# An attention block on one core: products with v by pairs of key tiles, whole-bank fp32 units, and wide work in a row-score bank

### What does this kernel compute?

```python
# x: (16, 512, 256) fp32; 16 heads of 16
x = x + attn(layernorm(x))      # q, k, v = xn @ w + b; rotary on q and k;
                                # softmax(q k^T / 4) @ v; @ wo + bo
x = x + ffn(layernorm(x))       # int8 quantisation by row (lhs) and column (rhs), product, rescale
```

### What was edited?

Products with v are issued in odd slots only, for two key tiles in a row. The units of q, k, v and wo fill the whole bank, two units per kind and batch, and stand in even slots at one position, between the second and third transposed-score matmul. The transposition of x and the ffn leave `shared` and use the bank pair `scores[1]` in an odd slot, ahead of the products; the row scores of that slot wait until the pair is emptied, by ScalarE and VectorE (x) or VectorE (ffn). The turned xq is moved by VectorE in one copy, no longer by ScalarE in two. ScalarE takes both halves of a rounded part in one place. Some offsets move by a slot or two. Helpers for a loop form are dropped, with the same unrolled slots issued.

```diff
-    [("xT", 0, -24, A), ("xT", 1, -24, E)]
-    + [("q", n, -21 + n // 2, (A, E)[n % 2]) for n in range(4)]
-    + [("k", n, -19 + n, E) for n in range(4)]
-    + [("v", n, -12 + n, E) for n in range(3)] + [("v", 3, -9, A)]
+    [("q", n, -24 + 2 * n, A) for n in range(2)]
+    + [("k", n, -20 + 2 * n, A) for n in range(2)]
+    + [("v", n, -12 + 2 * n, A) for n in range(2)]
     + [("maxT", g, 4 * g - 3, A) for g in range(QUADS)]
-    + [("wo", n, *at) for n, at in enumerate(((33, E), (34, E), (35, A), (35, E)))]
-    + [("xqT", 0, 41, C)]
-    + [("ffn", 0, 42, A), ("ffn", 1, 42, E)]
+    + [("wo", n, 32 + 2 * n, A) for n in range(2)]
+    + [("xqT", 0, 40, E)]
...
 # TensorE
+            def wide(s):
+                b = batch_at(s, TURN_X)
+                if b is not None:
+                    wait(pe, rowmax_done, rows_before(s))
+                    wait(pe, ln1_done, b + 1)
+                    wait(pe, ffn_moved, sum(place(c, FFN) < s for c in range(B)))
+                    for k in range(KT):
+                        for t in range(TT):
+                            last = nc.tensor.transpose(scores[1][:, k, t * P:(t + 1) * P], xn[:, t, k * P:(k + 1) * P], ident[:, :])
+                        last.then_inc(xT_full, 1)
+                b = batch_at(s, FFN)
+                if b is not None:
+                    wait(pe, rowmax_done, rows_before(s))
+                    wait(pe, shared_free, filled("xqT", 0, b))
+                    for n in range(TT):
+                        for k in range(KT):
+                            last = nc.tensor.matmul(scores[1][:, n // 2, n % 2 * D:(n % 2 + 1) * D], xqT[:, k, n * P:(n + 1) * P],
+                                                    rhs_q[:, k, :], start=(k == 0), stop=(k == KT - 1))
+                        if n % 2:
+                            last.then_inc(ffn_full, 1)
...
+                for kt in (2 * pair, 2 * pair + 1):
+                    for j in range(4):
+                        h = 4 * g + j
+                        last = nc.tensor.matmul(y_acc[LANE * j:LANE * j + VW, :], v_ones[:, b % 2, kt, h, :],
+                                                probs[:, h % 8, kt, :], start=(kt == 0), stop=(kt == TT - 1))
...
-                transposed_scores(s, r, 0)
-                row_scores(s, r, 0)
-                transposed_scores(s, r, 1)
-                products_with_v(s, r, False)
-                unit(s, r, A)
-                transposed_scores(s, r, 2)
-                row_scores(s, r, 1)
-                products_with_v(s, r, True)
-                unit(s, r, C)
-                transposed_scores(s, r, 3)
-                unit(s, r, E)
+                transposed_scores(s, 0)
+                row_scores(s, 0)
+                transposed_scores(s, 1)
+                wide(s)
+                products_with_v(s)
+                if s % 2 == 0:
+                    unit(s, A)
+                transposed_scores(s, 2)
+                row_scores(s, 1)
+                if s % 2:
+                    unit(s, A)
+                unit(s, C)
+                transposed_scores(s, 3)
+                unit(s, E)
...
 # ScalarE
-                unit(s, r, A)
-                take_parts(s, r, 0)
-                exp(s, r, 2)
-                unit(s, r, C)
-                take_parts(s, r, 1)
-                exp(s, r, 3)
-                rest_of_xqT(s, r)
-                unit(s, r, E)
+                move_xT(s)
+                take_parts(s, 0)
+                take_parts(s, 1)
+                exp(s, 2)
+                exp(s, 3)
+                unit(s, A)
+                unit(s, C)
+                unit(s, E)
```

More of the change, by code:

```diff
@@ L95, in place @@
     return 16 * b + offset
[L98 to L123, removed]
@@ L126, in at_batch @@
[L126 to L149, removed]
@@ L152, in wait_all @@
[L152 to L174, removed]
@@ L177, in quad_step, with unit_table, filled @@
-def quad_step(slot):
-    g, kt = divmod((slot - 4) % 16, 4)
-    return g, kt, 4 * g + 4 + kt
+def unit_table():
+    table = {}
+    for b in range(B):
+        for name, n, offset, pos in UNITS:
+            assert (place(b, offset), pos) not in table
+            table[place(b, offset), pos] = name, n, b
+    return table
+UNIT_AT = unit_table()
+ORDER = {UNIT_AT[key]: count for count, key in enumerate(sorted(UNIT_AT))}
+def filled(name, n, b):
+    return ORDER[name, n, b] + 1 if b >= 0 else 0
@@ L183, in build, with batch_at, wait, pair_of_slot @@
+def batch_at(slot, offset):
+    return next((b for b in range(B) if place(b, offset) == slot), None)
+def wait(eng, sem, value):
+    if value > 0:
+        eng.wait_ge(sem, value)
+def pair_of_slot(slot):
+    g, rest = divmod((slot - 4) % 16, 4)
+    return (g, rest // 2, 4 * g + 4 + rest) if rest % 2 else None
+def rows_before(slot):
+    return min(2 * (slot - ROWMAX), 2 * H * B)
 def build(nc, x, wq, bq, wk, bk, wv, bv, wo, bo, rhs, cos, sin, recips, out):
@@ L416, in slot @@
                     sp.dma_start(target, ffn_rows(b)[:, :, :]).then_inc(stored, 16)
-            slots(sp, slot)
+            for s in range(FIRST, END):
+                slot(s)
             sp.wait_ge(stored, 16 * B)
@@ L446, in normalise, with slot @@
                 last.then_inc(done, 1)
-            def slot(s, r):
-                if r is None and s == BIAS_SLOT:
+            def slot(s):
+                if s == BIAS_SLOT:
                     pool.wait_ge(bias_loaded, BIASES)
@@ L527, in _, with unit @@
             nc.scalar.activation(table_scratch, neg_half[:, :], ACT.Exp)
-            def unit(s, r, pos):
-                found = unit_at(s, r, pos)
-                if found is None or found[0] not in ("xT", "q", "k", "maxT", "xqT"):
+            def unit(s, pos):
+                found = UNIT_AT.get((s, pos))
+                if found is None or found[0] not in ("q", "k", "maxT"):
                     return
                 name, n, b = found
-                wait(act, shared_full, b, filled(name, n))
-                if name == "xT":
-                    nc.scalar.copy(xnT[:, n, :], shared[:, :]).then_inc(shared_free, 1)
-                elif name in "qk":
+                wait(act, shared_full, filled(name, n, b))
+                if name in "qk":
@@ L545, in unit @@
                 elif name == "maxT":
[L547 removed]
+                    wait(act, maxrow_loaded, 16 * MROWS * (4 * b + n))
                     nc.scalar.mul(maxparts[:, 0, :], shared[0:4 * TT, 0:P], -1.0).then_inc(max_rounded, 1)
[L549 to L556 removed]
@@ L558, in exp, with move_xT @@
-            def exp(s, r, kt):
+            def move_xT(s):
+                b = batch_at(s, TURN_X)
+                if b is not None:
+                    wait(act, xT_full, KT * b + 1)
+                    nc.scalar.copy(xnT[:, 0, :], scores[1][:, 0, :]).then_inc(xT_first_moved, 1)
+            def exp(s, kt):
                 h = s % H
-                b = batch_at(s, r, h)
+                b = batch_at(s, h)
                 if b is None:
                     return
-                wait(act, scoresT_full, b, lambda c: 64 * c + TT * h + kt + 1)
+                wait(act, scoresT_full, 64 * b + TT * h + kt + 1)
@@ L685, in row_maxima @@
-            def row_maxima(s, r, pair):
+                        wait(dve, pv_done, 4 * (b - 1))
+                    for u in range(2):
+                        last = nc.vector.tensor_tensor(
+                            v_ones[:, b % 2, 2 * n + u, :, 0:HD],
+                            shared[:, u * D:(u + 1) * D].rearrange("p (h d) -> p h d", d=HD),
+                            bv_all[:, :].rearrange("p (h d) -> p h d", d=HD), ALU.add)
+                    last.then_inc(shared_free, 1)
+                elif name == "wo":
+                    wait(dve, res_bias, b + 1)
+                    part = residual(b)[:, 2 * n:2 * n + 2, :].rearrange("p n d -> p (n d)")
+                    nc.vector.tensor_tensor(part, shared[:, :], part, ALU.add).then_inc(shared_free, 1)
+                elif name == "xqT":
+                    nc.vector.tensor_copy(xqT[:, :, :], shared[:, :].bitcast(BF16).rearrange("p (k t) -> p k t", k=KT)).then_inc(shared_free, 1)
@@ new lines, in move_wide @@
+            def move_wide(s):
+                b = batch_at(s, TURN_X)
+                if b is not None:
+                    wait(dve, xT_full, KT * (b + 1))
+                    nc.vector.tensor_copy(xnT[:, 1, :], scores[1][:, 1, :]).then_inc(xT_second_moved, 1)
+                b = batch_at(s, FFN)
+                if b is not None:
+                    for n in range(TT):
+                        if n % 2 == 0:
+                            wait(dve, ffn_full, 2 * b + n // 2 + 1)
+                        last = nc.vector.scalar_tensor_tensor(
+                            out=ffn_rows(b)[:, n, :], in0=scores[1][:, n // 2, n % 2 * D:(n % 2 + 1) * D],
+                            scalar=f_scale[:, n:n + 1], in1=rhs_scale[:, :], op0=ALU.mult, op1=ALU.mult)
```

(101 more changed lines are left out.)

284 lines of the change are left out of this document (132 added, 152 removed).

### What did one profiled run look like?

How to read it: one execution, slowest core, us unless ns; L and a number is a source line. 1 busy time by engine, 2 the same in 40 slices (tenths; PEclk the granted TensorE clock), 3 DMA queues, 4 the chain that set the end, 5 groups by cost and what they waited for, 6 DMA issues and landing times.

```text
span 1163.8 us, 16530 instructions
## 1 busy us (share of the span) xinstructions
PE 1057.3 (91%) x5578; PEld 446.4 (38%) x5578; DVE 837.5 (72%) x1143; ACT 765.7 (66%) x1474; POOL 633.7 (54%) x681
## 2 busy tenths in 40 slices
PE   4488999999999999999999999999999999999732
PEld 2242434444444444444344444444444444423211
DVE  2457677877878787887878777778878787788332
ACT  1216787767777777767777777777677777777600
POOL 3726262757567564657576575646575665521243
PEclk9998999999999999999999999999999999999965
DMA  3302124232334333342424343332424242320220
GB/s 110 103 24 95 34 83 102 68 99 66 114 71 128 75 107 89 89 111 54 110 57 124 74 125 79 101 93 77 93 71 117 60 129 57 115 70 21 57 64 18
DMA packets 95381, 97.09 MB, mean 83 GB/s; under 512 B 15554, under 2 KB 90946, under 8 KB 95298
## 3 DMA queue, kind: packets, MB, share of 16 engines
q1 hardware_dynamic: 93346, 94.47, 29.7%
q10 hardware_dynamic: 1952, 1.58, 0.5%
HBM read 27.27 MB, written 8.91 MB: 31 GB/s over the span
## 4 chain that ended last, share of the span: by engine, by line
PE 76%; DVE 11%; ACT 5%; issue 4%; POOL 2%; DMA 1%; POOLq 0%; SPq 0%; ACTq 0%; DVEq 0%
PE y_acc L897 19%; PE scoresT L864 17%; PE scores L879 15%; PE shared L850 13%; PE shared L841 10%; DVE rowmax L697 5%; ACT probs L567 4%; DVE f_amax L762 1%; DVE f L679 1%; PE shared L824 1%; PE shared L834 1%; ACT xqT L551 1%; DVE y_recip L750 1%; PE shared L828 1%; DMA yT<-recips 0%
## 5 line engine op out<-in xcount | busy, mean ns | idle before, releaser
L697 DVE TENSOR_REDUCE rowmax<-scores 128x2 f32<-128x1024 f32 x512 | 618.6, 1219 | 146.5 <-PE scores L879 144.6
L567 ACT ACTIVATE probs<-scoresT 128x512 f32<-128x512 f32 x1024 | 597.9, 601 | 171.2 <-PE scoresT L864 157.8
L864 PE MATMUL scoresT<-q_stack,k_stack 98*128 98x512 bf16 x1024 | 387.7, 383 | 18.6 <-ACT probs L567 14.4
L879 PE MATMUL scores<-k_stack,q_stack 96*128 96x512 bf16 x1024 | 308.6, 383 | 2.9 <-DVE rowmax L697 2.7
L897 PE MATMUL y_acc<-probs,v_ones 128*17 128x512 f32 x2048 | 270.3, 600 | 1.7 <-ACT y_quad L596 1.7
L864 PEld LDWEIGHTS scoresT<-q_stack,k_stack 98*128 98x128 bf16 x1024 | 97.7, 97 | 238.1 <-ACT probs L567 171.9
L879 PEld LDWEIGHTS scores<-k_stack,q_stack 96*128 96x128 bf16 x1024 | 100.7, 99 | 100.3 <-DVE rowmax L697 7.7
L543 ACT ACTIVATE qk<-shared,bqk 128x256 f32<-128x256 f32 x128 | 61.0, 477 | 73.6 <-PE shared L841 73.6
L497 POOL TENSOR_TENSOR parts<-qk,cos_sb 128x512 f32<-128x512 f32 x32 | 47.9, 1496 | 97.4 <-ACT qk L543 97.4
L459 POOL TENSOR_TENSOR parts<-qk,parts 128x1024 bf16<-128x1024 f32 x32 | 68.2, 2132 | 52.5 <-ACT parts L581 52.5
L500 POOL TENSOR_TENSOR parts<-qk,sin_sb 128x512 f32<-128x512 f32 x32 | 41.0, 1281 | 102.4 <-ACT qk L543 102.4
(11 more groups left out here) (80 smaller groups left out, 900.7 us busy)
## 6 DMA issues: line engine op xcount, KB each, us to landing
q_stack<-parts SPq DMA_DIRECT2D x192, 128.0 KB
k_stack<-parts SPq DMA_DIRECT2D x192, 128.0 KB
xn<-in_L_attn_x_dram SPq DMA_DIRECT2D x17, 512.0 KB, 8.0
y_raw<-y_quad SPq DMA_DIRECT2D x128, 64.0 KB
yT<-recips SPq DMA_DIRECT2D x32, 256.0 KB
x<-in_L_attn_x_dram SPq DMA_DIRECT2D x15, 512.0 KB, 4.2
out_dram<-f SPq DMA_DIRECT2D x15, 512.0 KB, 5.2
q_stack<-maxparts SPq DMA_DIRECT2D x128, 4.0 KB, 1.7
```

The source lines that it names most:

```text
L567: nc.scalar.activation(probs[:, h % 8, kt, :], scoresT[kt % 2][:, :], ACT.Exp, scale=SCALE).then_inc(exp_done, 1)
L697: nc.vector.tensor_reduce(rowmax[:, g % 2, col:col + 2], scores[pair][:, :, :], AX.X, ALU.max).then_inc(rowmax_done, 1)
L864: nc.tensor.matmul(scoresT[kt % 2][:, :], k_stack[:, parity(b), h, kt * P:(kt + 1) * P], q_stack[:, parity(b), h, :], start=True, stop=Tru ...
L879: last = nc.tensor.matmul(scores[pair][:, u, :], q_stack[0:ROWS, parity(b), h, qt * P:(qt + 1) * P], k_stack[0:ROWS, parity(b), h, :], sta ...
```

### How long did it take before?

| | |
|---|---|
| median of 3 runs | 1165.26 us (1162.59 to 1165.58) |
| profiled execution, its own time | 1165.82 us |
| its span | 1163.8 us |
| PE matmul busy | 1057.3 us (91%) |
| VectorE busy | 837.5 us (72%) |
| ScalarE busy | 765.7 us (66%) |
| GpSimd busy | 633.7 us (54%) |
| granted TensorE clock, mean | 0.975 |

### Faster or slower?

Slower: a run takes 3.3% more time than it did.

The changed kernel takes 1204.2 us (median of 4 runs, 1198.0 to 1206.6) against 1165.0 us before: ratio 1.033, 95% interval 1.029 to 1.038. It is 39 us slower.

What follows compares the result with a forecast made beforehand. TensorE was taken to bound the steady stretch, by queued work plus waits; +4.3 - 2.1 - 1 = +1.2 us per batch, about 19 us over sixteen, less some 5 in the last, gave 1178 us, range 1145 to 1200.

Steps and rivals of the forecast that it cites:

- 1 us for the ffn that waits for VectorE's copy: In the ffn: it waits for VectorE to copy the turned xq, about 1 us per batch.
- the 4.3: First term of the net sum per batch, +4.3 us, written without a breakdown, ahead of -2.1 and -1.
- 5 less at the end: Last batch: output units stop waiting for VectorE between quarters, some 5 us less.
- Pairing saves: Products with v: eight of sixteen groups per batch disappear, 1.6 us, plus half a microsecond from units no longer behind products.
- Merging the fp32 units gives nothing: fp32 units on TensorE: merging them gives next to nothing, since a unit already costs its columns.
- The burst costs time: Four exponentials hang on eight short matmuls: 0.3 us in nearly every slot, 4.8 us per batch against perhaps 1.5 before.
- The single shared bank's hand-offs go, 2 us per batch: At the single shared bank: about 2 us of handshakes per batch go away.

### Why the size was wrong, and the direction right by luck

**The main cause.** TensorE has the same work and waits longer for the engines that empty its banks. From the first to the last exponential the kernel grew by 55.3 us (1009.8 to 1065.1, 3.5 us per batch); a shorter head (11.2 us) and tail (4.2 us) hide part of it, and 39 us remain. In the steady stretch the granted clock reads 1.00 in both kernels, and the closest matmuls stand 0.215 us apart in both, so the clock is not the cause. The waits are of two kinds. Bursts: all heavy work of a slot stands in one place, so the four exponentials of a slot hang on eight short matmuls. With exponentials of half the width in both kernels the distance between them fell from 39 to 18.5 us, so some 20 us hang on how long the exponentials take, part of it through ScalarE's later moves of q. Hand-offs: banks and buffers come free later than their next user wants them. Moving the turned maxima earlier on ScalarE alone gave 6.5 us, letting store and load wait until the reciprocals' spread was used gave 12.7 us, and both with the turning of xq in another slot gave 26.6 us (1204.2 to 1177.6). The 20.5 us of the one kind and the 26.6 us of the other add up to more than 39, so they overlap; neither kind alone explains the result. Both follow from the new order in the queues: work that stood spread between the short matmuls now stands in one place, and moves that emptied a bank between two exponentials now stand behind the last.

**The sum was added up wrongly.** Its terms were 4.8 us of bursts against 1.5 before, 1 us for the ffn that waits for VectorE's copy, 2.1 us saved by pairing and 2 us of hand-offs saved at the shared bank. They make +3.3 + 1 - 2.1 - 2 = +0.2 us per batch. The prediction wrote +4.3 - 2.1 - 1 = +1.2, which counts the ffn's wait twice: once inside the 4.3 and once more by taking off 1 us instead of 2. By its own terms the forecast would have been 3 us more over sixteen batches and 5 less at the end, so about 1163 us, a hair faster than before. That it said slower is luck; the measured +3.5 us per batch lie far from either.

**Pairing saves: right, about the right size.** The prediction took 1.6 us per batch from eight fewer switches and half a microsecond from units no longer behind products. The paired group costs 1.85 us where two single ones cost 1.96, and the 0.1 us in front is paid once; over a batch the excess around products fell from 3.7 to 1.9 us. With pairing alone undone the kernel took 24.5 us more and a steady batch 2.3 us more (70.4 against 68.0), part of which is cover lost for the emptying of other banks. The Trainium skill, page "TensorEngine Tiling (Array Packing)", section "Key Properties", says that a change of tiling mode drains TensorE. The trace agrees in kind: the products, which use four column groups, cost 0.2 us beyond their columns each time they stand between full-width matmuls, and a fp32 unit of full width costs only 0.02 (0.87 us against 2 x 0.427).

**Merging the fp32 units gives nothing: right.** 1.73 us for a whole bank, 0.87 for half; behind all units together a batch has 0.5 us of excess, before 0.8.

**The burst costs time: right in kind, too large.** The prediction put 0.3 us on each of sixteen slots, 4.8 us against 1.5 before, so 3.3 us more. The distances in front of transposed scores, behind scores, grew from 1.5 to 3.5 us, by 2.0. In the changed kernel a burst lasts 1.81 us against the 1.49 of its columns only where products stand ahead of it; behind a unit it lasts 1.73, and in the four slots per batch with turned maxima the small transposition splits it and 0.2 us remain. So this term was too large by 1.3 us, which worked against the errors below.

**The single shared bank's hand-offs go, 2 us per batch: the step that failed.** It is the term that took 2 us of waits for the shared bank off every batch. There were not 2 us to save: by the distances between starts all waits in front of units, of x's turning and of the ffn made 1.0 us in the kernel before. The prediction counted the units that leave `shared` and not who empties the bank for those that stay. ScalarE now moves q and the maxima behind its fourth exponential, where the maxima and half of q's units had been moved ahead of the third, and VectorE's part of the maxima's move stands behind a row maximum. So waits in front of units, of x's turning and of the ffn rose from 1.0 to 3.1 us per batch. The sign was wrong: +2 instead of -1 with the 1 us allowed for the ffn. The ffn itself, which the prediction let wait 1 us per batch for VectorE's copy, waits hardly at all: it starts 0.38 us behind the transposed score ahead of it, of which 0.21 are that score's columns.

**Left out: the transfers.** The prediction put them at nothing. The store moved one slot forward and the spread of the reciprocals left later, so 1 MB of other transfers followed it directly. VectorE waited 1.4 us per batch for it, in front of row maxima, and TensorE up to 1.1 us for those. With the store and the load held back until the spread was used the kernel took 1191.5 us instead of 1204.2.

**Left out: the head.** It is 11.2 us shorter, which the prediction had not in its sum. The first batch has nothing to hide a hand-off behind: eight units of q and k with a return to ScalarE after each took 21.2 us before (16.72 to 37.88), and four take 14.5 us after (17.26 to 31.80). Timeline of TensorE, idle before and releaser in brackets, the kernel before and then the changed one:

```profile
16.72 2.05 PE L841 MATMUL shared<-xnT,wq_sb 128*128 128x256 f32 x4 [0.77 <-ACT xnT L537]
...
37.88 1.12 PE L801 MATMUL shared<-ident,probs 128*128 128x128 f32 x4 [0.56 <-ACT qk L543]
```

```profile
17.26 3.75 PE L777 MATMUL shared<-xnT,wq_sb 128*128 128x512 f32 x4 [0.94 <-DVE xnT L609]
21.79 3.71 PE L777 MATMUL shared<-xnT,wq_sb 128*128 128x512 f32 x4 [0.78 <-ACT qk L468]
26.28 1.98 PE L777 MATMUL shared<-xnT,wk_sb 128*128 128x512 f32 x4 [0.78 <-ACT qk L468]
29.04 1.98 PE L777 MATMUL shared<-xnT,wk_sb 128*128 128x512 f32 x4 [0.78 <-ACT qk L468]
31.80 0.66 PE L739 MATMUL shared<-ident,probs 128*128 128x128 f32 x4 [0.78 <-ACT qk L468]
```

Only about 3 of these 6.6 us are the four returns saved. The other 3.5 are the rate of TensorE, which was luck: of four units with the same columns the two of q took 3.75 and 3.71 us and the two of k 1.98 (the lower and the higher of its two levels, 1.2 and 2.4 GHz, though the granted clock reads 1.00 for both), while all eight half units before ran at the lower rate (2.05 us at 16.72, 1.13 for the same unit at 79.16). How many units fall under the lower rate differs from run to run: one where the three hand-offs were moved, three where pairing was undone. The first exponential started at 75.5 to 81.6 us in all kernels built on the changed one and at 89.9 and 90.5 in the two built on the one before, so a shorter head is real, and its exact size is not.

The tail came out nearly as said, 4.2 us shorter against 5 allowed: the last output units with VectorE's adds took 10.5 us in quarters before (1130.38 to 1140.86) and 7.3 in halves after (1175.71 to 1182.97). That the head and tail gained 15 us, of which the sum had 5, is what kept the result within 5 us of the stated range; per batch the error was large, +3.5 us against +1.2.

What stays open: what q's move put back ahead of the third exponential would give, since no run tried it, how the 26.6 us of the three edits together divide beyond the two measured alone, what a kernel without any of these hand-offs would take, and how much of the unpaired kernel's loss is switching and how much lost cover, since no run has the one without the other.

### What carries over to other kernels?

When work moves between positions in an in-order queue, cost each switch saved, and then write down for every bank it touches which engine empties it and what stands ahead of that move in the engine's own queue: here eight saved switches gave about 1.8 us per batch, and waits took some 5 back, 2.0 in bursts of exponentials and 3.1 in front of row maxima and small units. Heavy work spread between short matmuls is also time for the engine that consumes them; gathering it starves that engine in bursts although its busy share falls. A transfer that something waits for should not have a megabyte of uncritical ones right behind it, and a queue without a slot clock of its own issues them as soon as their semaphores allow.

### What was not expected of the hardware?

- An exponential of 128x512 takes 597 ns and one of 128x256 takes 384 ns (medians), so only 213 of the 597 ns go with half the columns. About 0.17 us of each is fixed, by the two points. Half the width takes 36% off an exponential; the distance between two transposed scores of the changed kernel fell all the same from 2.6 to 0.25 us per batch, since only the part that outlasts TensorE's own work is waited for.
- The second key tile of a paired group of products costs 0.87 us (1.85 - 0.98), its columns and hardly more: the excess is paid per switch and not per group.
- The 256 KB spread was usable within 6.4 us when nothing followed it and needed 8.0 us with 1 MB issued directly behind it on the same queue.
